# Encoder layers as seven half-size block products over 1024 rows, in place of direct products over two halves of 512

## The diff under test

The loop over halves is gone. Each layer of each encoder is one product of 1024x2048 by 2048x2048, taken in 2x2 blocks as seven products of 512x1024 by 1024x1024. `PRODUCTS` lists for each product which input blocks (`a`) and weight blocks (`b`) it takes, alone or as a sum or difference of two, which output blocks it starts, to which it adds, and which is then complete. A product is two groups (LEFT, RIGHT) of four steps; one step is a weight chunk of 128x1024 and 24 matmuls. For a weight sum two chunks are loaded and VectorE adds them (`sum_of_w`); for an input sum likewise (`sum_of_a`). The split input parts are kept for one product only (`ARING` of five chunks) and so made anew for each product. VectorE takes every group's banks into the output blocks in SBUF (`take_out`); the blocks that start in layer 2 are written by ScalarE. The top's share is done the same way, once, beside the first encoder's layer 1. Normalisation, transposes and GELU are placed at given steps of the last products of layer 1 and the first of layer 2 (`TURN`). Layer 2's blocks are split as 128x2048 pieces and stored when complete. Outside the encoders, one semaphore is moved from `top` to its caller.

```diff
+PRODUCTS = (
+    dict(a=((0, 0), None, 0), b=((0, 1), (1, 1), -1), starts=(((0, 1), 1), ((1, 1), 1)), adds=(), completes=None),
+    dict(a=((0, 0), (0, 1), 1), b=((1, 1), None, 0), starts=(((0, 0), -1),), adds=(((0, 1), 1),), completes=(0, 1)),
+    dict(a=((0, 0), (1, 1), 1), b=((0, 0), (1, 1), 1), starts=(), adds=(((0, 0), 1), ((1, 1), 1)), completes=None),
+    dict(a=((0, 1), (1, 1), -1), b=((1, 0), (1, 1), 1), starts=(), adds=(((0, 0), 1),), completes=None),
+    dict(a=((1, 1), None, 0), b=((1, 0), (0, 0), -1), starts=(((1, 0), 1),), adds=(((0, 0), 1),), completes=(0, 0)),
+    dict(a=((1, 0), (1, 1), 1), b=((0, 0), None, 0), starts=(), adds=(((1, 0), 1), ((1, 1), -1)), completes=(1, 0)),
+    dict(a=((1, 0), (0, 0), -1), b=((0, 0), (0, 1), 1), starts=(), adds=(((1, 1), 1),), completes=(1, 1)),
+)
+LEFT, TOPS, RIGHT = 0, 1, 2
...
+    NP = len(PRODUCTS)
+    RING, XRING, ARING = 3, 3, CH + 1
...
+    groups = [(E, L, p, kind) for E in range(ENC) for L in range(2) for p in range(NP)
+              for kind in (LEFT, TOPS, RIGHT) if kind != TOPS or (E == 0 and L == 0)]
...
+    steps = [(G, c) for G, g in enumerate(groups) for c in range(CH // 2 if g[3] == TOPS else CH)]
...
+    def a_job(s):
+        G, c = steps[s]
+        E, L, p, kind = groups[G]
+        if kind == LEFT and c < 2:
+            return a_of(E, L, p, 2 + c)
+        if kind == RIGHT and c in (1, 3):
+            a = a_of(E, L, p, CH) + c // 2
+            return a if a < NA else None
+        return None
...
+    TURN = {(0, 5, RIGHT): (0, 0), (0, 6, LEFT): (0, 4), (0, 6, RIGHT): (0, 8), (1, 0, LEFT): (0, 12),
+            (1, 0, RIGHT): (1, 8), (1, 1, LEFT): (1, 12), (1, 1, RIGHT): (1, 0), (1, 2, LEFT): (1, 4)}
...
-        raw = sb("enc_raw", [P, RAW, KB, N512], F32)
+        raw = sb("enc_raw", [P, RING, 2, KB, N512], F32)
...
-        x_high = sb("enc_x_high", [P, KT, HB], F32R)
-        x_low = sb("enc_x_low", [P, KT, HB], F32R)
-        h_high = sb("enc_h_high", [P, KT, HB], F32R)
-        h_low = sb("enc_h_low", [P, KT, HB], F32R)
-        h_rows = sb("enc_h_rows", [P, BT, KT * P], F32)
-        h1x = sb("enc_h1x", [P, 2, HB], F32)
-        b1_rows = sb("enc_b1_rows", [P, KT * P], F32)
+        a_high = sb("enc_a_high", [P, ARING, KB, N512], F32R)
+        a_low = sb("enc_a_low", [P, ARING, KB, N512], F32R)
+        a_temp = sb("enc_a_temp", [P, KB, N512], F32)
+        h_rows = sb("enc_h_rows", [P, HALVES * BT, D], F32)
+        blk_x = sb("enc_block_x", [P, 2 * BT, N512], F32)
+        blk_y = sb("enc_block_y", [P, 2 * BT, N512], F32)
+        blk_z = sb("enc_block_z", [P, 2 * BT, N512], F32)
...
+            def load_w(s):
+                G, c = steps[s]
+                E, L, p, kind = groups[G]
+                first, second, _ = PRODUCTS[p]["b"]
+                for n, blk in ((1, second), (0, first)):
+                    if blk is None:
+                        continue
+                    if s >= RING and n and product_of(s - RING)["b"][1] is not None:
+                        sp.wait_ge(w_summed, sums_to[s - RING])
+                    elif s >= RING:
+                        sp.wait_ge(w_low_done, s - RING + 1)
+                    kh, nh = blk
+                    if kind == TOPS:
+                        src = w_top1x[nh, kh * CH // 2 + c]
+                    else:
+                        src = w_enc[E, 4 * L + 2 * nh + kind // 2, kh * CH + c]
+                    sp.dma_start(raw[:, s % RING, n], src).then_inc(raw_ld[s % RING], 16)
...
+            def high_of_w(s):
+                if product_of(s)["b"][1] is None:
+                    act.wait_ge(raw_ld[s % RING], w_loads_to[s])
+                else:
+                    act.wait_ge(w_summed, sums_to[s])
+                if s >= RING:
+                    act.wait_ge(used, s - RING + 1)
+                nc.scalar.copy(w_high[:, s % RING], raw[:, s % RING, 0]).then_inc(w_high_done, 1)
...
+            def sum_of_w(s):
+                _, second, sign = product_of(s)["b"]
+                if second is None:
+                    return
+                dve.wait_ge(raw_ld[s % RING], w_loads_to[s])
+                nc.vector.tensor_tensor(raw[:, s % RING, 0], raw[:, s % RING, 0], raw[:, s % RING, 1],
+                                        ALU.add if sign > 0 else ALU.subtract).then_inc(w_summed, 1)
+            def low_of_w(s):
+                dve.wait_ge(w_high_done, s + 1)
+                nc.vector.tensor_tensor(w_low[:, s % RING], raw[:, s % RING, 0], w_high[:, s % RING].bitcast(F32),
+                                        ALU.subtract).then_inc(w_low_done, 1)
...
+            def take_out(G, part):
+                E, L, p, kind = groups[G]
+                product = PRODUCTS[p]
+                columns = L == 1 or kind == TOPS
+                if (kind == TOPS and part) or not (product["adds"] or (product["starts"] and not columns)):
+                    return
...
+                for t in range(2 * part, 2 * part + 2):
+                    bank = banks[:, G % 2, t]
+                    if not columns:
+                        for blk, sign in product["starts"]:
+                            cols = slice((2 * blk[1] + n) * N512, (2 * blk[1] + n + 1) * N512)
+                            if sign > 0:
+                                ins = nc.vector.tensor_tensor(rows_of(blk, n, t), bank, b1_rows[:, cols], ALU.add)
+                            else:
+                                ins = nc.vector.tensor_tensor(rows_of(blk, n, t), b1_rows[:, cols], bank, ALU.subtract)
+                    for blk, sign in product["adds"]:
+                        if kind == TOPS:
+                            out = top_blk[blk][:, t]
+                        else:
+                            out = part_of(blk, n)[:, t] if columns else rows_of(blk, n, t)
+                        ins = nc.vector.tensor_tensor(out, out, bank, ALU.add if sign > 0 else ALU.subtract)
+                if part or kind == TOPS:
+                    ins.then_inc(dve_out, 1)
...
+            def split(E, blk, n):
+                dve.wait_ge(split_high, splits_to(E, blk, n))
+                part = part_of(blk, n)
+                nc.vector.tensor_tensor(part.bitcast(F32R), part, high_stage(n), ALU.subtract).then_inc(split_low, 1)
...
+            for s in range(len(steps)):
+                G, c = steps[s]
+                E, L, p, kind = groups[G]
+                job = a_job(s)
+                if s + 3 < len(steps):
+                    sum_of_w(s + 3)
+                if job is not None:
+                    sum_of_a(job)
+                if (L, p, kind, c) in ((0, 5, RIGHT, 0), (1, 0, RIGHT, 0)):
+                    scales(E, L)
+                if s + 2 < len(steps):
+                    low_of_w(s + 2)
+                if c < 2 and G:
+                    take_out(G - 1, c)
+                if job is not None:
+                    low_of_a(job)
+                done = groups[G - 1] if kind != RIGHT or kinds(E, L) == (LEFT, RIGHT) else groups[G - 2]
+                if c == 2 and G and done[1] == 0 and done[3] != TOPS and PRODUCTS[done[2]]["completes"]:
+                    statistics(group_at[done])
+                if c == 3 and (L, p, kind) in ((0, 5, LEFT), (1, 0, LEFT)):
+                    moments(E, L)
+                for of in split_at.get(s, ()):
+                    split(*of)
...
+            def turn(E, G, half, first):
+                wait_out(G - 1)
+                pe.wait_ge(ln_done, norms_to(E, half, first // 8))
+                for j in range(first, first + 4):
+                    for t in range(BT):
+                        last = nc.tensor.transpose(banks[:, (G + 1) % 2, j % 4, t * P:(t + 1) * P],
+                                                   h_rows[:, half * BT + t, j * P:(j + 1) * P], ident[:])
+                    last.then_inc(turned, 1)
...
+            for s in range(len(steps)):
+                G, c = steps[s]
+                E, L, p, kind = groups[G]
+                if c == 0:
+                    if G >= 2:
+                        wait_out(G - 2)
+                    if G and groups[G - 1][1:] in TURN:
+                        half, first = TURN[groups[G - 1][1:]]
+                        pe.wait_ge(gelu_done, turns_to(groups[G - 1][0], half, first + 3))
+                if c == CH - 1 and (L, p, kind) in TURN:
+                    turn(E, G, *TURN[L, p, kind])
+                pe.wait_ge(w_low_done, s + 1)
+                if kind == LEFT:
+                    pe.wait_ge(a_low_done, a_of(E, L, p, c) + 1)
+                if kind == TOPS:
+                    for k in range(2 * KB):
+                        a = a_of(E, L, p, 2 * c + k // KB) % ARING
+                        for m in range(2):
+                            cols = slice(k % 2 * 2 * P + m * P, k % 2 * 2 * P + (m + 1) * P)
+                            last = high_low_products(nc.tensor, banks[:, G % 2, m],
```

(246 more changed lines are left out.)

412 lines of the change are left out of this document (155 added, 257 removed).

## What the kernel has to compute

```python
def enc(W1, b1, g, be, W2, b2):
    h = jax.nn.gelu(_ln(x @ W1.T + b1, g, be), approximate=False)
    return (h @ W2.T + b2).reshape(Bsz, N, D)
sr = enc(er_W1, er_b1, er_g1, er_be1, er_W2, er_b2)
si = enc(ei_W1, ei_b1, ei_g1, ei_be1, ei_W2, ei_b2)
...
h = jnp.concatenate([z, r_x], axis=1)
h = jnp.maximum(h @ W_top1 + b_top1, 0.0)
```

## Where the time went without the edit

| | |
|---|---|
| median of three runs | 3020.34 us |
| the profiled execution, its own time | 3020.98 us |
| its span in the profile | 3018.9 us |
| TensorE matmul busy | 2760.7 us (91%), 13272 instructions |
| VectorE busy | 1732.0 us (57%) |
| ScalarE busy | 1277.2 us (42%) |
| mean granted TensorE clock | 0.957 of full speed |
| DMA | 421.74 MB, mean 140 GB/s |

### Its profile

One profiled execution on the slowest core, in us unless ns is written; L12 is line 12 of the kernel. 1 busy time (PEld: TensorE's weight loads), 2 busy tenths in 40 slices (PEclk: granted clock), 3 DMA queues, 4 the chain that ended last, 5 costly groups with the idle time before them and its releaser, 6 DMA issues. The chain is left out here.

```text
span 3018.9 us, 34071 instructions
## 1 busy us (share of the span) xinstructions
PE 2760.7 (91%) x13272; PEld 2318.3 (77%) x13272; DVE 1732.0 (57%) x1674; ACT 1277.2 (42%) x2185; POOL 508.5 (17%) x259
## 2 busy tenths in 40 slices
PE   8999999999799999999978999999899978991668
PEld 6878888888688788887867888888778867781666
DVE  3343232432333422325224799999986789978855
ACT  2132221322212322113212677777874467645631
POOL 5000000000000000000002477677743200000000
PEclk9999999999899999999998999999999989995789
DMA  5323433234433244233425556555456645654200
GB/s 184 98 91 133 153 126 98 98 126 153 148 104 98 98 154 153 97 98 99 154 100 168 165 174 185 155 157 146 147 209 232 242 153 197 245 204 134 77 32 0
DMA packets 257144, 421.74 MB, mean 140 GB/s; under 512 B 12170, under 2 KB 188474, under 8 KB 245587
## 3 DMA queue, kind: packets, MB, share of 16 engines
q1 hardware_dynamic: 218082, 339.10, 34.9%
q10 hardware_dynamic: 37712, 80.23, 7.4%
q0 software_dynamic: 1184, 0.18, 0.1%
HBM read 320.90 MB, written 104.86 MB: 141 GB/s over the span
## 5 line engine op out<-in xcount | busy, mean ns | idle before, releaser
L271 DVE TENSOR_TENSOR enc_w_low<-enc_raw,enc_w_high 128x1024 fp32r<-128x1024 f32 x272 | 332.9, 1224 | 956.6 <-ACT enc_w_high L179 956.6
L179 ACT CAST enc_w_high<-enc_raw 128x1024 fp32r<-128x1024 f32 x272 | 286.9, 1055 | 1122.4 <-PE enc_banks L24 1122.2
L22 PE MATMUL enc_banks<-enc_w_high,enc_x_high 128*128 128x512 f32 x1024 | 400.8, 391 | 27.9 <-DVE enc_w_low L271 27.9
L22 PE MATMUL enc_banks<-enc_h_high,enc_w_high 128*128 128x512 f32 x1024 | 400.5, 391 | 8.8 <-DVE enc_h_low L343 8.8
L23 PE MATMUL enc_banks<-enc_w_low,enc_x_high 128*128 128x512 f32 x1024 | 400.5, 391 | 0.0
L24 PE MATMUL enc_banks<-enc_w_high,enc_x_low 128*128 128x512 f32 x1024 | 400.1, 391 | 0.0
L23 PE MATMUL enc_banks<-enc_h_low,enc_w_high 128*128 128x512 f32 x1024 | 400.0, 391 | 0.0
L24 PE MATMUL enc_banks<-enc_h_high,enc_w_low 128*128 128x512 f32 x1024 | 399.8, 390 | 0.0
L979 ACT ACTIVATE att_pv<-att_v,att_wts 128x128 f32<-128x128 f32 x976 | 292.8, 398 | 0.7 <-POOL att_wv_low L1357 0.7
L1357 POOL TENSOR_TENSOR att_wv_low<-att_w_raw,att_wv_high 128x256 fp32r<-128x256 f32 x16 | 18.2, 1155 | 1545.1 <-ACT att_wv_high L928 1545.1
L22 PEld LDWEIGHTS enc_banks<-enc_w_high,enc_x_high 128*128 128x128 f32 x1024 | 193.5, 189 | 68.8 <-DVE enc_w_low L271 28.4
(11 more groups left out here) (260 smaller groups left out, 5206.7 us busy)
## 6 DMA issues: line engine op xcount, KB each, us to landing
enc_raw<-w_enc SPq DMA_DIRECT2D x256, 512.0 KB, 3.5
rows<-s_scratch SPq DMA_DIRECT2D x64, 1024.0 KB, 6.0
s_scratch<-enc_h_rows ACTq DMA_DIRECT2D x32, 1024.0 KB, 4.9
o_scratch<-att_pv ACTq DMA_DIRECT2D x64, 256.0 KB, 4.0
rows<-o_scratch SPq DMA_DIRECT2D x16, 1024.0 KB, 5.9
pos_z<-z_scratch SPq DMA_DIRECT2D x16, 1024.0 KB, 6.3
enc_raw<-x_st SPq DMA_DIRECT2D x16, 512.0 KB, 4.4
enc_raw<-w_top1x SPq DMA_DIRECT2D x16, 512.0 KB, 3.4
```

The lines of the kernel that those rows point to most:

```text
L22: pe.matmul(out, w_high, x_high, start=first, stop=False)
L179: nc.scalar.copy(w_high[:, ring], raw[:, slot(n)]).then_inc(high_done, 1)
L271: nc.vector.tensor_tensor(w_low[:, ring], raw[:, slot(n)], w_high[:, ring].bitcast(F32), ALU.subtract).then_inc(low_done, 1)
```

## Forecast, written ahead of the run

TensorE was taken to bound the encoders, where the change acts. From 3020 us, minus 184 for matmuls and 25 for transitions, plus 48 for waits and 5 for the end, gave 2864 us, range 2820 to 2930.

## On the chip

New time over old: 0.9263, so faster.

The changed kernel takes 2796.73 us (median of four runs, 2794.97 to 2798.6) against 3019.65 us for the kernel before on the same chip (median of four): ratio 0.9263, 95% interval 0.9247 to 0.9279, or 223 us less. The forecast was 2864 us, 2820 to 2930.

A forecast was written before the change was run, and what follows sets the result against it.

The forecast's parts named there:

- Removed matmuls: Encoder layers and top's share on TensorE: 816 matmuls fewer at 0.226 us, 184 us saved, all on the path.
- Waits behind VectorE and the loads: Encoder steps: bunched VectorE work and DMA loads make TensorE wait 0.2 us per step, 48 us over 238 steps.
- Transitions: Encoder normalisation phases: transposes now stand between products, the 256 transposes stay; gain put at 25 us.
- start-up waits: TensorE's 28 us of start-up waits in the kernel before, left roughly as they are.
- these four phases: Four normalisation phases in the kernel before: 44 us of TensorE's 1517 busy us, with 9 + 6 us of waits around them.
- DMA: First layers' loads: on average 1.35 MB a step, 249 GB/s, taking about 0.76 of the engines.
- The end: Larger last split and store: 5 us added.
- The rival: VectorE's chain behind the loads paces the steps: 1.0 us wait each, 238 us, about 3054 us; slower given 0.05.

## Afterwards

### Why the prediction was right in its main term and wrong in the sum

The main cause of the outcome is the removed matmuls. TensorE sets the pace of the encoders before and after (busy for 1517 of 1560 us, and for 1324 of 1340 us), and 816 matmuls fewer at 0.2267 us are 185 of the 223 us. With the first product issued twice, which brings the count back to that of before and leaves all the added work in place, the kernel took 2981.3 us: 184.6 us came back.

The prediction took 184 us for the matmuls, 25 us for transitions, and then gave back 48 us for waits and 5 us for the end: 156 us in all. Term by term:

- **Removed matmuls, 184 us.** Right, to within 1 us.
- **Waits behind VectorE and the loads, 0.2 us a step, 48 us.** This is the step that failed. After the start TensorE waits in the encoders only twice, for 4.7 us together; with the slow matmuls behind them that is about 7 us, or 0.03 us a step. Both waits are for the first GELU of an encoder, to which ScalarE comes late after waits of 3.0 and 3.2 us for VectorE to add two input chunks; none is for a low part or, directly, for a load. The price of 0.2 us was an estimate without a row behind it, and two things made VectorE look nearer to the limit than it was. First, its work was added up from the durations of its records, 263 us in a first layer of 303. When VectorE has no wait, its operations of 128x1024 start 1.135 us apart while each record is 1.22 us long; the second encoder's first layer shows 250 us busy of 314, 80% instead of 87%. Second, a bunch of VectorE's work was taken to cost something although the weights are made two steps ahead. It costs nothing while VectorE's work fits into the product: between 786 and 815 us VectorE is busy without a break and TensorE too, and in the fullest product VectorE is busy for 41.7 of 43.5 us. What lies beyond was measured: with every weight sum of the first layers done twice, that product takes 48 us with VectorE busy all the time, and the kernel takes 26.5 us more; with every one done three times, 58 us, and 103.6 us more. With the weights made one step ahead instead of two, the kernel loses 10.2 us.
- **Transitions, 25 us, and start-up waits left as they are.** Too small: the forecast put 25 us on the waits and transposes around the four normalisations, and 39 us went outside the matmuls: with the count of matmuls restored the kernel is still 38.9 us faster than before. The prediction read 28 us of start-up waits and left them as they are, but 15.7 us of them stood at the start of the second half, and over 1024 rows there is no second start. The matmuls behind that wait ran at half clock as well (0.43 us apart), about 3 us more. The four normalisations of before, one for each half and encoder, each held TensorE for two gaps of 1.7 and 2.5 us and for transposes paced by GELU; of these the change leaves one gap of 2.6 to 2.9 us for each encoder. The forecast's 44 us for these four phases were also about 9 us too low, since it set all 6528 matmuls against a stretch that ends before the last 38 of them; and 35 us of such time are the transposes, of which 27 us stay. With the loop over halves written out in the kernel before, nothing else, 11.3 us went: the loop's turn is part of this gain. The rest, some 28 us, goes by the start times with the order of the work; no run changes that order alone.
- **DMA.** Right in the mean: the forecast was 249 GB/s at 0.76 of the engines in a first layer; measured were 260 GB/s at 0.72 in the second encoder's. At its start, from 690 to 735 us, it was 356 GB/s at 0.94. VectorE waited 13.6 us for the loads of that layer, 5.8 us at the longest, and TensorE stood for none of them.
- **The end, 5 us for a larger last split and store.** About 2 us: the attention's first wait grew from 25.1 to 26.8 us.

The rival, that VectorE's chain behind the loads sets the pace of the steps and costs 238 us of waits, did not come about. It shows, in single products of the first layers, once every weight sum there is done three times. The changed kernel is not there, but its fullest product is within 2 us of it, nearer than the 80% of the layer tells.

### What to carry to other kernels

Where TensorE was the bound and the others had room, trading matmuls for sums paid the full price of the matmuls. Check the room of the busiest helper product by product and not by its mean over a layer: 41.7 us of work beside 43.5 us of matmuls cost nothing here, more work than matmul time cost the difference, at a mean share of 84% of the layer already. Let the helper work a step or two ahead, and count it by start-to-start times of adjacent operations, not by record lengths. Look also at what stands in order behind it on the other engines: the two waits that were left came by way of ScalarE. List every wait of the old kernel and ask which of them still has a place in the new order: a wait at a loop's turn or a second start can be worth as much as the term in doubt. To price a removed term, put it back alone: doubling one product told the matmuls' share to within 1 us.

### What the runs showed of the hardware

A record of VectorE is longer than the time it holds the engine: adjacent operations of 128x1024 f32 start 1.135 us apart (median) at a recorded 1.22 us, reads of a 128x512 bank 0.60 us apart at 0.68 us, as its timeline in the changed kernel shows (start, us):

```profile
673.16 1.22 DVE L469 TENSOR_TENSOR enc_raw<-enc_raw 128x1024 f32<-128x1024 f32 x1
674.30 1.29 DVE L492 TENSOR_TENSOR enc_a_temp<-enc_h_rows 128x512 f32<-128x512 f32 x2
675.50 1.22 DVE L474 TENSOR_TENSOR enc_w_low<-enc_raw,enc_w_high 128x1024 fp32r<-128x1024 f32 x1
676.63 0.68 DVE L548 TENSOR_TENSOR enc_block_x<-enc_block_x,enc_banks 128x512 f32<-128x512 f32 x1
677.23 0.68 DVE L548 TENSOR_TENSOR enc_block_y<-enc_block_y,enc_banks 128x512 f32<-128x512 f32 x1
```

The Trainium skill, "Perfetto Trace Analysis", section "Optimizing Scalar/DVE Operations", says that the profiled latency holds about twice the access overhead that the engine is busy for, because the acknowledgement of the write overlaps with the next instruction. The trace agrees that the record is the longer one, by 0.08 us in both cases; the overheads that the Trainium skill gives there, about 60 ns for SBUF and about 125 ns for PSUM, lie to both sides of that, and the measured number decides.

A stop of TensorE can cost more than its length. In the kernel before, after the wait of 15.7 us, matmuls of 512 columns start 0.43 us apart instead of 0.227:

```profile
780.01 0.39 PE L24 MATMUL enc_banks<-enc_h_high,enc_w_low 128*128 128x512 f32 x1
796.10 0.80 PE L22 MATMUL enc_banks<-enc_w_high,enc_x_high 128*128 128x512 f32 x1 [15.70 <-DVE enc_w_low L271]
796.69 0.63 PE L23 MATMUL enc_banks<-enc_w_low,enc_x_high 128*128 128x512 f32 x1
797.12 0.63 PE L24 MATMUL enc_banks<-enc_w_high,enc_x_low 128*128 128x512 f32 x1
```

The stretch behind the stop, in the kernel before, with the granted clock behind the busy times:

```profile
796.00:802.00 6.00, 5.90 (x14) 4.66 (x15) 3.54 (x4) 1.54 (x2) 0.00 (x0) 0.50 0.95 337
```

The clock of 0.50 is the lower of the two levels of 1.2 and 2.4 GHz. The Trainium skill, "TensorE: Matmul & The Clock Gate", section "Wait — 56ns, not 53.3ns?", gives 426.7 ns from start to start for 512 columns on the cold array; the trace agrees (0.427 us). Not every stop is followed by such matmuls: in the changed kernel, after the wait of 2.3 us at 342 us they go on 0.227 us apart, and after the one of 2.5 us at 979 us seven intervals of 0.43 us follow.

The turn of a loop of long bodies stopped ScalarE for 8.45 us with nothing that the profile shows to wait for; with the loop written out that stop is gone. The Trainium skill, "Runtime: NRT & Kernel Launch", section "Instruction fetch mechanics", says that a taken branch out of the loaded window has to fetch its target by DMA before it goes on; that this is the cause here no run shows.
